# Up weights held stationary in the routed tiles of a mixture-of-experts layer

## The diff under test

In the changed kernel the weights are the stationary operand of the up multiplication and the tokens the moving one, so the result has units on partitions and is what `tile_down` needs. `hidden_T` and the copy behind it are gone. Since the stationary operand is read at a fixed address, VectorE first copies the expert's 512 up columns from `up_raw` into one of three buffers `WB`; it loads the expert's number into a register of its own for that (`weights`). The up result stands in three PSUM banks in turn instead of two, the down result in two instead of one.

The core of the diff:

```diff
-            def hidden_T(i):
-
-                if i >= 2:
-                    dve.wait_ge(td_ok, i - 1)
-                dve.wait_ge(th_ok, i + 1)
-                dve.tensor_copy(HT[:, i % 2, :, :], ps[:, TH + i % 2, 0:FH * P].rearrange("p (f t) -> p f t", f=FH)
-                                ).then_inc(the_ok, 1)
+            def weights(i):
+
+                if i % SLOTS == 0:
+                    dve.wait_ge(eid_ok, i // SLOTS + 1)
+                e = dve.value_load(EID[0:1, i // SLOTS, i % SLOTS:i % SLOTS + 1], min_val=0, max_val=NE - 1)
+                if i >= 3:
+                    dve.wait_ge(tu_ok, i - 2)
+                dve.tensor_copy(WB[i % 3], up_flat[:, bass.ds((e + 1) * (2 * F), 2 * F)]).then_inc(wb_ok, 1)
...
-            for i in range(NTILES + 1):
-                if i >= 1:
-                    hidden_T(i - 1)
-                if i < NTILES:
-                    hidden(i)
+            weights(0)
+            weights(1)
+            for i in range(NTILES):
+                if i + 2 < NTILES:
+                    weights(i + 2)
+                hidden(i)
                 if i == 0:
                     route_slots(1)
...
-            def tile_up(i, e):
-
+            def tile_up(i):
+
+                pe.wait_ge(wb_ok, i + 1)
                 pe.wait_ge(txe_ok, i + 1)
-                if i >= 2:
-                    pe.wait_ge(tm_ok, i - 1)
-                mm(ps[:, UP + i % 2, :], XT[:, i % 3, :], up_flat[:, bass.ds((e + 1) * (2 * F), 2 * F)],
-                   start=True, stop=True).then_inc(tu_ok, 1)
+                if i >= NUP:
+                    pe.wait_ge(tm_ok, i - NUP + 1)
+                for q in range(2 * FH):
+                    last = mm(ps[:, UP + i % NUP, q * P:(q + 1) * P], WB[i % 3][:, q * P:(q + 1) * P], XT[:, i % 3, :],
+                              start=True, stop=True)
+                last.then_inc(tu_ok, 1)
...
                 if i < NTILES:
-                    tile_up(i, experts[i])
+                    tile_up(i)
                     if i + 1 < NTILES:
                         experts[i + 1] = expert(i + 1)
-                elif i == NTILES:
-                    shared_up(SH1)
-                if 0 <= i - 1 < NTILES:
-                    hidden_T(i - 1)
                 if i >= 2:
                     tile_down(i - 2, experts[i - 2])
+            shared_up(SH1)
```

More of the change, by code:

```diff
@@ L117, in layer_kernel @@
         XT = tok[:, 0:3 * P].rearrange("p (n t) -> p n t", n=3)
-        HT = tok[:, 3 * P:7 * P].rearrange("p (n f t) -> p n f t", n=2, f=FH)
         YS = late[:, :].rearrange("p (n a d) -> p n a d", n=2, a=TRI)
@@ L123, in layer_kernel @@
         TSIL = vx_flat[:, 0:2 * F].rearrange("p (n f) -> p n f", n=2)
-        THID = vx_flat[:, 2 * CH:2 * CH + 2 * F].rearrange("p (n f) -> p n f", n=2)
+        THID = vx_flat[:, 2 * CH:2 * CH + 3 * F].rearrange("p (n f) -> p n f", n=3)
+        WB = [vx_flat[:, at:at + 2 * F] for at in (2 * CH + 3 * F, 2 * CH + 5 * F, 2 * F)]
         Y = PR[:, :, :, :].rearrange("p n a t -> p (n a t)").rearrange("p (t k d) -> p t k d", t=GT, k=2)
@@ L199, in layer_kernel @@
         tu_ok = sem("tu_ok"); ts_ok = sem("ts_ok"); tm_ok = sem("tm_ok")
-        th_ok = sem("th_ok"); the_ok = sem("the_ok")
+        wb_ok = sem("wb_ok")
         td_ok = sem("td_ok"); tde_ok = sem("tde_ok")
@@ L205, in layer_kernel @@
         out_ok = sem("out_ok")
-        UP, TX, TH, TD, RM = 0, 2, 4, 6, 7
+        UP, TX, TD, RM = 0, (3, 6), 4, 7
+        NUP, NTD = 3, 2
         SG, SU, SY = 0, 2, 4
@@ L609, in tokens_T @@
                 act.wait_ge(tx_ok, i + 1)
-                act.activation(XT[:, i % 3, :], ps[:, TX + i % 2, 0:P], ACT.Copy).then_inc(txe_ok, 1)
+                act.activation(XT[:, i % 3, :], ps[:, TX[i % 2], 0:P], ACT.Copy).then_inc(txe_ok, 1)
             def gated(i):
@@ L616, in gated @@
                 act.wait_ge(tu_ok, i + 1)
-                act.activation(TSIL[:, i % 2, :], ps[:, UP + i % 2, 0:F], ACT.Silu).then_inc(ts_ok, 1)
+                act.activation(TSIL[:, i % 2, :], ps[:, UP + i % NUP, 0:F], ACT.Silu).then_inc(ts_ok, 1)
             def rows_out(i):
@@ L624, in rows_out @@
                 act.wait_ge(td_ok, i + 1)
-                act.activation(YS[:, k % 2, i % TRI, :], ps[:, TD, 0:D], ACT.Copy).then_inc(tde_ok, 1)
+                act.activation(YS[:, k % 2, i % TRI, :], ps[:, TD + i % NTD, 0:D], ACT.Copy).then_inc(tde_ok, 1)
             for c in range(SH1):
@@ L635, in _ @@
                     tokens_T(i + 2)
-                if i >= 3:
-                    rows_out(i - 3)
                 gated(i)
-            for i in range(NTILES - 3, NTILES):
+                if i >= 2:
+                    rows_out(i - 2)
+            for i in range(NTILES - 2, NTILES):
                 rows_out(i)
@@ L905, in shared @@
                     if c == SH1:
-                        dve.wait_ge(th_ok, NTILES)
+                        dve.wait_ge(td_ok, NTILES)
                     dve.wait_ge(si_ok, n + 1)
@@ L932, in hidden @@
             def hidden(i):
-                if i >= 2:
-                    dve.wait_ge(th_ok, i - 1)
+                if i >= 3:
+                    dve.wait_ge(td_ok, i - 2)
                 dve.wait_ge(ts_ok, i + 1)
-                dve.tensor_tensor(THID[:, i % 2, :], TSIL[:, i % 2, :], ps[:, UP + i % 2, F:2 * F],
+                dve.tensor_tensor(THID[:, i % 3, :], TSIL[:, i % 2, :], ps[:, UP + i % NUP, F:2 * F],
                                   op=ALU.mult).then_inc(tm_ok, 1)
-            def hidden_T(i):
-                if i >= 2:
-                    dve.wait_ge(td_ok, i - 1)
-                dve.wait_ge(th_ok, i + 1)
-                dve.tensor_copy(HT[:, i % 2, :, :], ps[:, TH + i % 2, 0:FH * P].rearrange("p (f t) -> p f t", f=FH)
-                                ).then_inc(the_ok, 1)
+            def weights(i):
+                if i % SLOTS == 0:
+                    dve.wait_ge(eid_ok, i // SLOTS + 1)
+                e = dve.value_load(EID[0:1, i // SLOTS, i % SLOTS:i % SLOTS + 1], min_val=0, max_val=NE - 1)
+                if i >= 3:
+                    dve.wait_ge(tu_ok, i - 2)
+                dve.tensor_copy(WB[i % 3], up_flat[:, bass.ds((e + 1) * (2 * F), 2 * F)]).then_inc(wb_ok, 1)
+            dve.wait_ge(sb_ok, NB * H)
+            dve.wait_ge(wld, 16 * 2 * NEX)
             dve.wait_ge(un_ok, NB * TT)
@@ L1246, in shared_down @@
                 if SH1 <= c < SH1 + 2:
-                    pe.wait_ge(the_ok, NTILES)
+                    pe.wait_ge(tde_ok, NTILES)
                 elif c >= 2:
@@ L1264, in tokens_T @@
                     pe.wait_ge(su_ok, SH1 * FH)
-                pe.transpose(ps[:, TX + i % 2, 0:P], XS[:, k % 2, i % TRI, :], ident).then_inc(tx_ok, 1)
+                pe.transpose(ps[:, TX[i % 2], 0:P], XS[:, k % 2, i % TRI, :], ident).then_inc(tx_ok, 1)
             def expert(i):
@@ L1271, in expert, with tile_down @@
                 return pe.value_load(EID[0:1, i // SLOTS, i % SLOTS:i % SLOTS + 1], min_val=0, max_val=NE - 1)
-            def tile_up(i, e):
+            def tile_up(i):
+                pe.wait_ge(wb_ok, i + 1)
                 pe.wait_ge(txe_ok, i + 1)
-                if i >= 2:
-                    pe.wait_ge(tm_ok, i - 1)
-                mm(ps[:, UP + i % 2, :], XT[:, i % 3, :], up_flat[:, bass.ds((e + 1) * (2 * F), 2 * F)],
-                   start=True, stop=True).then_inc(tu_ok, 1)
-            def hidden_T(i):
+                if i >= NUP:
[4 more added lines that the diff above has]
+                last.then_inc(tu_ok, 1)
+            def tile_down(i, e):
                 pe.wait_ge(tm_ok, i + 1)
-                if i >= 2:
-                    pe.wait_ge(the_ok, i - 1)
+                if i >= NTD:
+                    pe.wait_ge(tde_ok, i - NTD + 1)
                 else:
@@ L1288, in hidden_T @@
                 for v in range(FH):
[L1289 to L1299, removed]
+                    last = mm(ps[:, TD + i % NTD, 0:D], THID[:, i % 3, v * P:(v + 1) * P],
+                              dn_flat[:, bass.ds((e + 1) * (FH * D) + v * D, D)], start=v == 0, stop=v == FH - 1)
                 last.then_inc(td_ok, 1)
```

## What the kernel has to compute

```python
gates = sigmoid(xf @ Wg)
vals, idx = top_k(gates, 2)
vals = vals / vals.sum(axis=-1, keepdims=True)
shared = silu(xf @ Ws1) * (xf @ Ws3) @ Ws2
h = silu(xf @ We1[e]) * (xf @ We3[e])      # only for the two experts e of a token
routed = sum over the two of  w[t, e] * (h @ We2[e])
out = (shared + routed) / 3
```

## Where the time went without the edit

| what | value |
| --- | --- |
| runs of the kernel before, us | 578.56, 582.22, 584.53 (median 582.22) |
| profiled execution, us | 580.12 |
| its span in the profile, us | 578.3 |
| TensorE busy | 490.3 us, 85% of the span |
| VectorE, ScalarE, GpSimd busy | 66%, 50%, 59% |
| granted TensorE clock, mean | 0.919 |

### Profiler output for the unedited kernel

The page is one execution under the profiler, slowest core; times in us unless marked ns, Lnnn a source line. Parts: engine busy times, 40 slices in busy tenths (PEclk is TensorE's granted clock), DMA queues, the critical chain, the costliest instruction groups (busy, mean ns, idle before and its releaser), DMA issues. The chain is left out here.

```text
span 578.3 us, 11457 instructions
## 1 busy us (share of the span) xinstructions
PE 490.3 (85%) x3270; PEld 339.4 (59%) x3270; DVE 383.5 (66%) x988; ACT 287.5 (50%) x701; POOL 342.1 (59%) x535
## 2 busy tenths in 40 slices
PE   3689999999999998997995976757999999997920
PEld 2346777666767775775764643434666666664620
DVE  5588999989899997885997724415444444672451
ACT  2017676777667775774773663112545454542200
POOL 5766668786678766774680176716770077602773
PEclk9659999999999998998997996958999999998975
DMA  4612211332223326735220011112442245413232
GB/s 143 158 26 56 58 36 36 77 84 58 53 61 83 82 45 166 193 79 146 45 57 1 4 47 34 52 56 80 136 129 83 79 123 132 127 55 94 71 90 64
DMA packets 61858, 46.24 MB, mean 80 GB/s; under 512 B 7408, under 2 KB 57840, under 8 KB 61808
## 3 DMA queue, kind: packets, MB, share of 16 engines
q1 hardware_dynamic: 57712, 37.22, 25.3%
q0 software_dynamic: 4096, 8.40, 5.2%
HBM read 15.97 MB, written 16.52 MB: 56 GB/s over the span
## 5 line engine op out<-in xcount | busy, mean ns | idle before, releaser
L762 DVE TENSOR_REDUCE MX<-ps 128x2 f32<-128x512 f32 x256 | 168.4, 684 | 31.9 <-PE ps L1026 29.2
L516 ACT ACTIVATE PR<-ps 128x512 f32<-128x512 f32 x256 | 146.4, 596 | 80.1 <-PE ps L1043 78.8
L1026 PE MATMUL ps<-KZ,QK 96*128 96x512 f32 x256 | 121.0, 479 | 15.0 <-DVE MX L762 10.2
L1043 PE MATMUL ps<-QK,KZ 104*128 104x256 f32 x512 | 115.4, 310 | 8.5 <-DMA QK<-MT 7.0
L1043 PEld LDWEIGHTS ps<-QK,KZ 104*128 104x128 f32 x512 | 91.6, 194 | 41.2 <-issue 17.3
L385 POOL DMA_INDIRECT PR<-ys,SLOT x64 | 60.7, 949 | 76.2 <-issue 45.7
L416 POOL TENSOR_SCALAR KZ<-QK,cst 128x256 fp32r<-128x256 f32 x192 | 89.2, 483 | 0.0
L1278 PE MATMUL ps<-up_raw,tok 128*128 x156 | 81.8, 607 | 0.0
L368 POOL DMA_INDIRECT xs<-XN,SLOT x64 | 61.8, 966 | 33.4 <-issue 18.8
L945 DVE COPY tok<-ps 128x256 f32<-128x256 f32 x78 | 33.0, 423 | 65.3 <-PE ps L1289 62.6
L996 PE MATMUL ps<-PR,VX 128*32 128x256 f32 x1024 | 70.4, 393 | 1.3 <-ACT PR L516 0.9
(11 more groups left out here) (115 smaller groups left out, 725.7 us busy)
## 6 DMA issues: line engine op xcount, KB each, us to landing
QK<-HL SPq DMA_DIRECT2D x192, 64.0 KB, 2.1
xs<-zero SPq DMA_DIRECT2D x6, 832.0 KB, 6.5
HL<-xs SPq DMA_DIRECT2D x26, 192.0 KB, 2.6
ys<-late SPq DMA_DIRECT2D x26, 192.0 KB
up_raw<-in_w_up SPq DMA_DIRECT2D x9, 256.0 KB, 2.7
out<-X SPq DMA_DIRECT2D x8, 256.0 KB, 2.4
dn_raw<-in_w_down SPq DMA_DIRECT2D x9, 128.0 KB, 2.5
QK<-MT SPq DMA_DIRECT2D x64, 8.0 KB
```

Of the source, the lines that this page charges most:

```text
L516: act.activation(PR[:, h % 8, :, :], ps[:, SB + (pb + h) % 3, :].rearrange("p (a t) -> p a t", a=TT), ACT.Exp, scale=SCALE).then_inc(ex_ok, 1)
L762: dve.tensor_reduce(MX[:, qt, 2 * hp:2 * hp + 2], ps[:, SA + u % 2, :].rearrange("p (h k) -> p h k", h=2), op=ALU.max, axis=AX.X).then_inc ...
L1026: mm(ps[:, SA + u % 2, :], QK[0:KA, pa, 0, g, qt * P:(qt + 1) * P], KZ[0:KA, pa, g, j:j + 2, :], start=True, stop=True).then_inc(sa_ok, 1)
L1043: last = mm(ps[:, SB + (pb + h) % 3, kt * S:(kt + 1) * S], KZ[0:KB, pb, g, j, kt * P:(kt + 1) * P], QK[0:KB, pb, 0, g, :], start=True, sto ...
```

## Forecast, written ahead of the run

TensorE's own work was taken to bound the loop. Loop -14.1, start +1.0 and end -4.7 sum to -17.8 us: 562.3 against the profiled 580.12, plus 2.1 for the median, forecast 564.5 us (range 560.5 to 577).

## On the chip

Change in run time: -3.3%.

| | before | changed kernel |
| --- | --- | --- |
| runs, us | 578.56, 582.22, 583.21, 584.53 | 560.20, 562.12, 562.84, 565.65 |
| median, us | 582.72 | 562.48 |
| ratio | | 0.9666 [0.9596, 0.9737] |
| profiled execution, its span, us | 580.12, 578.3 | 565.65, 563.8 |

What follows compares the result with a forecast made beforehand.

Steps and rivals of the forecast that it cites:

- What bounds the loop: Routed loop: TensorE's own work sets the pace, busy 25.00 us of 25, one tile every 1.63 us without a gap.
- What goes, what comes on TensorE: Per tile: `hidden_T` saves 0.21 us, eight up passes cost 0.02 more; 0.19 us less, 14.1 us over 74 turns.
- within 1%: Outcome class for the whole kernel: a change under some 1% (5.8 us), indistinguishable from no change; chance 0.12.
- the one at 570 to 576: Rival in the loop: VectorE needs 1.55 us a tile or TensorE's sequencer up to 1.60; chance 0.15.
- TensorE's register work: Behind `tile_up`: expert-number load 0.30 + 0.15 us stays covered; dispatching eight more passes taken as costing nothing.
- rows 5's reading: VectorE's weight copy: one input at half the two-input price a column, so 512 columns cost 0.42 us.
- DVE has only 0.16 us to spare: VectorE in the loop: needs 1.28 us of each 1.44 us tile if nothing overlaps, so a queue-stopping register load threatens most.
- GpSimd losing the copies' time: Rival at scatter and gather: GpSimd stands still for whole copies, 32 transfers take 57 us, total 577 to 579; chance 0.14.
- Slower, by copies that wait for whole transfers: Rival in the loop: copies wait for GpSimd's instruction to end, some 36 tiles take 2.24 us, total 593; chance 0.07.
- The start: Before the loop's steady part: the up pass of 395.46 waits for `weights(3)`, some 1.0 us later (bounds 0.5 and 2).
- The end: Last up pass to gather: shared matmuls now come after the last `tile_down`, 5.7 us instead of 10.4, gain 4.7 us.
- The total: Whole kernel: -14.1 + 1.0 - 4.7 = -17.8 us, giving 562.3 us on the profile and 564.5 us forecast.

Runs made afterwards that it cites:

- those two kernels: The changed kernel (1.449 us a tile), and the kernel before without `hidden_T` and its copy, with ScalarE's new order (1.414 us a tile, 564.42 us against 580.1).

## Review

### Why the prediction was right, and where it was lucky

**What bounds the loop.** Right: TensorE was at its own pace in both kernels, for its passes add up to the time of a tile (1.63 of 1.635 us before, 1.44 of 1.449 after). It was not the whole truth. A loop of 1.60 us through ScalarE's row copy lay 0.03 us under it, and the earlier trace rows cannot show this: even with 0.18 us a tile to spare TensorE is shown busy 24.87 of 25. "No gap in it to win, only work to take away" holds down to 1.60 us and no further.

**What goes, what comes on TensorE.** 0.19 us a tile was predicted, 1.635 - 1.449 = 0.186 measured, and the three stretches of the tile came out at the predicted 0.44, 0.11 and 0.89. The eight loads are hidden as the earlier trace rows said. The reverse edit (two transposes) gives 0.22. These tile times are medians. 74 x 0.186 is 13.8 us, and the loop gained 14.7: before, six tiles took 1.72 to 1.80 us, 0.7 us together, and in the changed kernel none beyond its first turns is long. The kernel with two transposes put back has none either, so this part came with the banks or the order. But the term stood on a condition that I did not write down: something had to open the loop through the row copy. The change brought two things that each do it, a second down bank and ScalarE's new order. I gave the banks and the order no price and no part: that the forecast met the condition was luck. By the run with neither, the loop's gain without them would have been 0.7 us in place of 14.7; the sum would have been about -4, "within 1%". None of my rivals was that case; the one at 570 to 576 had the pace of 1.60, from another cause.

**TensorE's register work.** Taken at nothing, and it is next to nothing: a tile takes 1.449 us where its passes add up to 1.44. The forecast speaks of eight more passes; counted with the transposes that went, a tile has 13 in place of 9.

**VectorE.** The copy was put at 0.42 us and took 0.427; rows 5's reading, that one input goes at half the price a column, fits. Part of that is luck: the operation of 692 ns in rows 5 reads one input from PSUM and that of 291 does not, so its price a column came from unlike operations. The load took 0.31 + 0.19 us of sequencer work (predicted 0.45). "DVE has only 0.16 us to spare" was too careful: with a second copy of 0.43 the pace still held. Whether the copy is needed at all, or TensorE could load its weights from an address in a register, no run tests.

**GpSimd losing the copies' time.** The mechanism is there, the size is not. The 32 transfers of a group took 0.7 to 1.7 us more, where whole copies would have cost 17, and behind the start no wait of TensorE in the loop comes of it. The Trainium skill's page "SBUF — State Buffer", section "Who interferes with whom", says that when VectorE works in a two-port mode, which a copy can enter, it or GpSimd, whichever issues first, holds the shared pair of ports for its whole instruction and the other stands still. By that rule, as the forecast used it, the sum would have been about -4. The trace agrees that copies delay the transfers (none, one and two copies a tile give 40.1, 41.4 and 44.5 us for the first gather) and disagrees on how much: 14 of the 78 copies lie wholly inside a transfer, and both take their usual time. The measurement decides. Which part of a transfer a copy holds up, and in which mode the copy ran, no run shows.

**Slower, by copies that wait for whole transfers.** Not seen: the longest of 78 copies took 673 ns.

**The start.** +1.0 predicted (bounds 0.5 and 2); +1.87 and +0.27 in two profiles of the same kernel. The first up pass came 1.6 and 1.2 us later than before, counted from the first token transpose (predicted 1.2). Most of the difference between the two profiles is the clock. In both, TensorE had stood idle for 10.7 to 10.9 us ahead of that transpose; over the first tile's up passes the granted clock was still 0.50 (1.2 GHz) in the first, whose eight passes took 2.08 us, and already 1.00 (2.4 GHz) in the second, where they took 1.16. Busy time in that stretch, columns as in the earlier trace rows, of the first profile:

```profile
391.80:393.80 2.00, 1.93 (x9) 1.93 (x10) 0.87 (x3) 0.00 (x0) 0.00 (x0) 0.50 0.26 77
```

and of the second:

```profile
391.80:393.80 2.00, 1.98 (x17) 1.98 (x18) 1.22 (x4) 0.55 (x2) 0.00 (x0) 1.00 0.26 78
```

The profile of before in the table had the clock at 0.50 there too, so +1.87 compares like with like. The same start at a clock of 1.00 is in the trace of the kernel before with the shared chunk moved: 12.18 us, against 13.17 of the second profile, or +0.99. So the term is right at the higher clock and short by 0.9 us at the lower.

**The end.** -4.7 predicted, -5.1 measured: 3.5 to 3.8 for the order, the rest for the shorter chain that the working had counted with it. From the end of the last up pass to the gather it is 5.3 us, not 5.7, since the combine half began ahead of that end. The shared chunks were late for nothing, as predicted: from the gather on, the time is the same 48 us.

**The total.** The sum was met within 0.2 and 1.7 us, the medians' drop (20.2 us against 17.7) less closely. With a part ahead of the change that ends up to 6.3 us earlier or later, a forecast within 2.0 us is in part chance.

### What to carry to other kernels

An engine that is shown busy all the time in a loop may still have time to spare, and does not say how far the pace can fall: add up its passes, and before pricing work that goes, follow each buffer that is handed round (who writes, who empties it, what stands ahead of the emptying in that engine's order) and give the second slowest loop its number. An edit that "costs nothing", such as another bank or another order, may be what the gain hangs on; ask of each what the new pace would be without it. Where the time of an untouched part differs from run to run, count from its end.

### What the runs showed of the hardware

- A VectorE copy of 128 x 512 float32 within SBUF took 427 ns (413 to 673), against 692 for the two-input operation of that size in the earlier trace rows; two in a row started 0.34 us apart.
- Beside such copies, one in each 1.45 us, 32 indirect transfers took 40.8 to 41.4 us in place of 39.7 to 40.1; with two in each, 42.9 to 44.5.
- Swapping the operands, eight passes of 128 columns for two of 512, cost 1.449 - 1.414 = 0.035 us a tile, the only difference in TensorE's passes between those two kernels.
- A register load on VectorE's sequencer took 0.31 us and its register operations 0.19, and VectorE's own work stood idle some 0.36 us before the copy behind it.
